# Scores 13 half steps behind the maxima, and their rows copied by two queues, in two narrow attention layers

**Profile.** How to read it: one execution, slowest core, us unless ns; L and a number is a source line. 1 busy time by engine, 2 the same in 40 slices (tenths; PEclk the granted TensorE clock), 3 DMA queues, 4 the chain that set the end, 5 groups by cost and what they waited for, 6 DMA issues and landing times. The chain is left out here.

```text
span 1598.6 us, 30039 instructions
## 1 busy us (share of the span) xinstructions
PE 1384.1 (87%) x10374; PEld 746.0 (47%) x10382; DVE 1062.1 (66%) x3274; ACT 779.0 (49%) x1105; POOL 649.2 (41%) x504
## 2 busy tenths in 40 slices
PE   6999888459999999998349999998999489999981
PEld 4444365426666666666223333334677223333331
DVE  4988652266667666664788777763666887777725
ACT  3777633236666566654114555554533135555550
POOL 4766424316676666777642113200600522432000
PEclk8999988759999999999567999999999779999995
DMA  4666644335343243400153334401200122223001
GB/s 155 214 215 214 240 138 144 120 126 211 146 153 119 69 150 146 153 1 1 19 127 74 72 86 100 86 2 46 49 1 1 40 46 44 38 48 61 7 1 30
DMA packets 87992, 147.60 MB, mean 92 GB/s; under 512 B 15875, under 2 KB 61086, under 8 KB 84261
## 3 DMA queue, kind: packets, MB, share of 16 engines
q1 hardware_dynamic: 84510, 116.94, 25.9%
q10 hardware_dynamic: 1824, 25.17, 4.0%
q0 software_dynamic: 1520, 3.68, 0.9%
HBM read 93.66 MB, written 45.11 MB: 87 GB/s over the span
## 5 line engine op out<-in xcount | busy, mean ns | idle before, releaser
L1888 DVE CUSTOM_DVE_ANT_0 a_junk<-a_psM,a_madd 128x512 bf16<-128x512 f32 x512 | 332.0, 683 | 89.4 <-issue 86.6
L1834 ACT ACTIVATE a_probs<-a_psE 128x1024 f32<-128x1024 f32 x256 | 262.3, 1025 | 213.1 <-PE a_psE L1723 212.1
L2289 DVE TENSOR_REDUCE a_mx<-a_psM 128x1 f32<-128x512 f32 x236 | 148.1, 669 | 124.8 <-PE a_psM L2114 124.8
L1723 PE MATMUL a_psE<-a_maddT,res_identb 64*128 64x512 bf16 x1024 | 221.3, 386 | 2.1
L1700 PE MATMUL a_psM<-narrow_k_op,narrow_q_op 57*128 57x512 bf16 (+1 forms) x512 | 153.2, 413 | 43.3 <-DMA narrow_q_op<-a_y_parts 21.2
L2251 ACT ACTIVATE a_probs<-a_psE 128x1024 f32<-128x1024 f32 x128 | 130.9, 1025 | 86.1 <-PE a_psE L2136 82.8
L197 POOL TENSOR_SCALAR res_xn<-res_X,res_mv,n_rstd 128x128 f32<-128x128 f32 x32 | 27.0, 853 | 349.2 <-DVE n_rstd L183 349.2
L1734 PE MATMUL a_psO<-a_probs,narrow_values 128*32 128x256 f32 x2048 | 162.8, 391 | 2.7 <-ACT a_probs L1834 1.1
L2084 POOL TENSOR_TENSOR a_half_sum<-a_probs 128x1024 f32<-128x1024 f32 x64 | 150.7, 2355 | 33.7 <-ACT a_probs L2251 33.5
L2132 PE MATMUL a_psE<-a_qT,a_kT 64*128 64x256 f32 x1024 | 134.2, 382 | 0.0
L2148 PE MATMUL a_psO<-a_probs,a_values 128*64 128x256 f32 x1024 | 124.6, 385 | 0.8 <-ACT a_o_raw L2235 0.8
(11 more groups left out here) (342 smaller groups left out, 2497.0 us busy)
## 6 DMA issues: line engine op xcount, KB each, us to landing
wide_k<-a_k_stage SPq DMA_DIRECT2D x32, 512.0 KB, 3.6
a_k_part<-wide_k SPq DMA_DIRECT2D x64, 256.0 KB, 3.3
wide_v<-a_v_stage SPq DMA_DIRECT2D x24, 512.0 KB, 4.2
a_kT<-wide_k ACTq DMA_DIRECT2D x6, 2048.0 KB, 8.4
a_values<-wide_v ACTq DMA_DIRECT2D x6, 2048.0 KB, 9.0
keys<-a_parts SPq DMA_DIRECT2D x96, 64.0 KB, 2.0
narrow_q_op<-a_y_parts SPq DMA_DIRECT2D x192, 32.0 KB
narrow_k_op<-keys SPq DMA_DIRECT2D x30, 192.0 KB
```

What stands on the lines that cost most here:

```text
L1723: return pe.matmul(psE[s % 2][:, j, :, :], res.identb[group, :], maddT[r][group, s % 2 * 2:s % 2 * 2 + 2, :], start=False, stop=last, skip ...
L1834: act.activation(probs[:, head:head + 2, k:k + 2, :], psE[s % 2][:], ACT.Exp).then_inc(exped, 1)
L1888: dve.tensor_tensor_reduce(junk[j][:], psM[j][:], madd[r][:, t, :], 1.0, -3.0e38, ALU.add, ALU.max, mx[r][:, max_place(h, t):max_place(h, ...
L2289: dve.tensor_reduce(mx[r][:, at:at + 1], max_bank(2 * p + t, j, first), AX.X, ALU.max).then_inc(max_read, 1)
```

**Old kernel.**

| what | value |
|---|---|
| time, median of 3 (lowest, highest) | 1598.42 us (1597.38, 1603.74) |
| the profiled execution: its own time, its span | 1600.32 us, 1598.6 us |
| TensorE busy over the span | 1384.1 us (87%) |
| TensorE busy 955 to 995 us (layer 2), granted clock | 37.82 of 40 us, 1.00 |
| TensorE busy 1360 to 1400 us (layer 3), granted clock | 38.96 of 40 us, 1.00 |
| TensorE busy 835 to 875 us (start of layer 2), granted clock | 35.99 of 40 us, 0.72 |
| TensorE's wait for the first queries, layer 2, layer 3 | 10.5 us, 10.7 us |
| first maxima on TensorE, layer 2, layer 3 | at 827.97 us, at 1273.40 us |
| VectorE's last split of queries, layer 2, layer 3 | ends 827.20 us, 1273.90 us |
| SyncE's issue of one row of maxima, median | 0.635 us |
| GpSimd's masks of one batch in layer 3 | 1359.96 to 1370.00 us |
| a copy of 192 KB issued by GpSimd, issue to landing | 4.6 us |

**Reference program.**

```python
energy = jnp.einsum('bhse,bhke->bhsk', qh, kh) * scale
energy = jnp.where(keep, energy, neg)          # layer 2: a mask tensor per batch, mask[b, q, k]
attn = jax.nn.softmax(energy, axis=-1)         # layer 2: exp(s - max) / (1 + sum)
out = jnp.einsum('bhsk,bhke->bhse', attn, vh)
return out @ Wo.T + bo
x = x + jnp.tanh(g_xattn[3]) * _L3_xattn_ref(...)
```

**Patch.** Slots move forward and the scores follow by 13 half steps, so the loop is three half steps shorter. The maxima's copies and the first batch's queries are split by row group: SyncE issues group 0, GpSimd (the queries: ScalarE) group 1. GpSimd's program becomes one sequence of copies and masks. The four chunks of queries get a buffer each. In layer 3 the bias is spread once to a tile, scaled by the gate, and added to x by GpSimd.

```diff
-        MAX_SLOTS, READ_SLOT, OUT_SLOT, BACK_SLOT, PROJECT_SLOT, V_SLOT = (10, 1), 3, 5, 7, 9, 12
+        LAG = 13
+        MAX_SLOTS, READ_SLOT, OUT_SLOT, BACK_SLOT, PROJECT_SLOT, V_SLOT = (8, 0), 1, 3, 5, 7, 11
+        def scored_now(v, r, s):
+            return (v - 1, (r - 1) % RING, s + HEADS - LAG) if s < LAG else (v, r, s - LAG)
...
+        def maxima_rows(eng, r, half, j, landed):
+            n = HALF // 2
+            for c in range(3):
+                at = j * GROUP_ROWS + rows + c
+                eng.dma_start(q_op[r][at:at + 1, half * n:(half + 1) * n, :].rearrange("o h (t q) -> o (h t) q", q=P),
+                              max_parts[half][j * n * QT:(j + 1) * n * QT, c, :]).then_inc(landed[half], 16)
...
                 def maxima(v, r, half):
                     sp.wait_ge(max_split, (2 * v + half + 1) * n_split)
-                    n = HALF // 2
-                    for c in range(3):
-                        for j in range(2):
...
+                    maxima_rows(sp, r, half, 0, max_in)
                 load_masks(0, 0)
                 load_keys(0, 0)
-                load_queries(0, 0)
+                sp.wait_ge(split, 4)
+                query_rows(sp, 0, 0, 0)
...
             @block.gpsimd
-                for u in range(RING):
+                for u in range(2):
                     masks(u, u, 0, True)
-                with pool.Fori(1, 2) as i:
-                    for r in range(RING):
-                        masks(RING * i + r, r, i, False)
-                for u in range(2 * RING, B):
-                    masks(u, u % RING, u // RING, False)
+                if cfg.q_bias:
+                    pool.wait_ge(bias_tiled, 1)
+                    for t in range(NTILE):
+                        pool.tensor_tensor(res.X[:, t, :], res.X[:, t, :], bias_tile[:], ALU.add).then_inc(bias_added, 1)
+                for v in range(B):
+                    pool.wait_ge(max_split, (2 * v + 1) * n_split)
+                    maxima_rows(pool, v % RING, 0, 1, max_in_other)
+                    if v + 2 < B:
+                        masks(v + 2, (v + 2) % RING, (v + 2) // RING, v + 2 < RING)
+                    pool.wait_ge(max_split, (2 * v + 2) * n_split)
+                    maxima_rows(pool, v % RING, 1, 1, max_in_other)
             @block.tensor
+                if cfg.q_bias:
+                    pe.wait_ge(row_done, 1)
+                    pe.matmul(psX[:, 0:D], res.ones[0:1, :], bias_row[:], start=True, stop=True).then_inc(bias_spread, 1)
...
-                            pe.matmul(y, res.ones[0:1, :], bias_row[:], start=True, stop=False)
-                        last = pe.matmul(y, AT[:, t * P:(t + 1) * P], wo[:], start=not cfg.q_bias, stop=True)
+                        last = pe.matmul(y, AT[:, t * P:(t + 1) * P], wo[:], start=True, stop=True)
...
                 def score(w, r, s, first):
                     if s % HALF == 0:
-                        pe.wait_ge(max_in[s // HALF], 96 * (w + 1))
+                        pe.wait_ge(max_in[s // HALF], 48 * (w + 1))
+                        pe.wait_ge(max_in_other[s // HALF], 48 * (w + 1))
...
-                    for s in range(HEADS):
+                    for s in range(HEADS if take_max else LAG):
+                        w, at, es = scored_now(v, r, s)
...
             @block.scalar
+                act.wait_ge(split, 4)
+                query_rows(act, 0, 0, 1)
+                if cfg.q_bias:
+                    act.wait_ge(bias_spread, 1)
+                    act.activation(bias_tile[:], psX[:, 0:D], ACT.Copy, scale=res.gates[:, cfg.gate:cfg.gate + 1]).then_inc(bias_tiled, 1)
```

More of the change, by code:

```diff
@@ L1508, in narrow_attention @@
         k_op, q_op, values, wq, wv, wo = nb.k_op, nb.q_op, nb.values, nb.wq[cfg.keys], nb.wv[cfg.keys], nb.wo[cfg.keys]
-        bias_row, bqs = ph.sb("bias_row", [1, D]), ph.sb("bqs", [P, 1])
-        y = [ph.sb(f"y{i}", [P, CHUNK]) for i in range(2)]
+        bias_row, bqs, bias_tile = ph.sb("bias_row", [1, D]), ph.sb("bqs", [P, 1]), ph.sb("bias_tile", [P, D])
+        bias_spread, bias_tiled, bias_added = ph.sem("bias_spread"), ph.sem("bias_tiled"), ph.sem("bias_added")
+        y = [ph.sb(f"y{i}", [P, CHUNK]) for i in range(NCHUNK)]
         y_rest = ph.sb("y_rest", [P, CHUNK])
@@ L1547, in narrow_attention @@
         max_turned, max_split = ph.sem("max_turned"), ph.sem("max_split")
-        max_in = [ph.sem(f"max_in{i}") for i in range(2)]
+        max_in, max_in_other = ([ph.sem(f"{n}{i}") for i in range(2)] for n in ("max_in", "max_in_other"))
         v_made, v_out = ph.sem("v_made"), ph.sem("v_out")
@@ L1553, in narrow_attention, with query_rows @@
         pad_taken, pad_mixed = ph.sem("pad_taken"), ph.sem("pad_mixed")
-        MAX_SLOTS, READ_SLOT, OUT_SLOT, BACK_SLOT, PROJECT_SLOT, V_SLOT = (10, 1), 3, 5, 7, 9, 12
-        STATS_SLOT = PROJECT_SLOT - 1
-        n_split = 4
+        LAG = 13
+        MAX_SLOTS, READ_SLOT, OUT_SLOT, BACK_SLOT, PROJECT_SLOT, V_SLOT = (8, 0), 1, 3, 5, 7, 11
+        def scored_now(v, r, s):
+            return (v - 1, (r - 1) % RING, s + HEADS - LAG) if s < LAG else (v, r, s - LAG)
+        STATS_SLOT = LAG - B + 1
+        n_split = 4
+        def query_rows(eng, u, r, j):
+            n, b = u // 2, u % 2
+            for part, (first, end) in enumerate(RUNS):
+                for c in range(first, end):
+                    at = j * GROUP_ROWS + c * HEAD_E
+                    eng.dma_start(q_op[r][at:at + HEAD_E], y_parts[n][j * GROUP_ROWS:(j + 1) * GROUP_ROWS, part, b * S:(b + 1) * S]).then_inc(loaded[r], 16)
         def steps(eng, step):
@@ L1591, in load_queries @@
                 def load_queries(u, r):
[L1592 to L1595, removed]
-                            for j in range(2):
-                                at = j * GROUP_ROWS + c * HEAD_E
-                                sp.dma_start(q_op[r][at:at + HEAD_E], y_parts[n][j * GROUP_ROWS:(j + 1) * GROUP_ROWS, part, b * S:(b + 1) * S]).then_inc(loaded[r], 16)
+                    sp.wait_ge(split, 4 * (u // 2) + 4)
+                    for j in range(2):
+                        query_rows(sp, u, r, j)
                 def maxima(v, r, half):
                     sp.wait_ge(max_split, (2 * v + half + 1) * n_split)
-                    n = HALF // 2
-                    for c in range(3):
[L1605 to L1608, removed]
+                    maxima_rows(sp, r, half, 0, max_in)
                 load_masks(0, 0)
                 load_keys(0, 0)
-                load_queries(0, 0)
+                sp.wait_ge(split, 4)
+                query_rows(sp, 0, 0, 0)
                 load_masks(1, 1)
@@ L1686, in project @@
                         y = psX[:, t * P:(t + 1) * P]
-                        if cfg.q_bias:
-                            if t == 0:
-                                pe.wait_ge(row_done, 1)
-                            pe.matmul(y, res.ones[0:1, :], bias_row[:], start=True, stop=False)
-                        last = pe.matmul(y, AT[:, t * P:(t + 1) * P], wo[:], start=not cfg.q_bias, stop=True)
+                        last = pe.matmul(y, AT[:, t * P:(t + 1) * P], wo[:], start=True, stop=True)
                     last.then_inc(projected, 1)
@@ L1703, in turn_maxima @@
                 def turn_maxima(v, r, half):
+                    if cfg.q_bias and r == 0 and half == 0:
+                        pe.wait_ge(bias_tiled, 1)
                     pe.wait_ge(max_read, (v * HEADS + (half + 1) * HALF) * QT)
@@ L1740, in step @@
                 def step(v, r, turn, inner=False):
-                    take_max, take_exp, finish = inner or v < B, inner or v >= 1, inner or v >= 2
-                    before, first = (r - 1) % RING, not inner and v <= 1
+                    take_max, after_first, finish = inner or v < B, inner or v >= 1, inner or v >= 2
                     if take_max:
-                        if first and v == 0:
+                        if not inner and v == 0:
                             pe.wait_ge(nb.first_keys, 16 * n_keys)
@@ L1746, in step @@
                         pe.wait_ge(loaded[r], 16 * (n_loads * (turn + 1) - (n_keys if r == 0 else 0)))
-                    if take_exp:
-                        pe.wait_ge(masked, v * 2)
+                    if after_first:
                         pe.wait_ge(v_out, 2 * v)
-                    for s in range(HEADS):
+                    for s in range(HEADS if take_max else LAG):
+                        w, at, es = scored_now(v, r, s)
+                        take_exp = after_first or s >= LAG
+                        first = not inner and v == (0 if s >= LAG else 1)
@@ L1751, in step @@
                         if take_exp:
-                            score(v - 1, before, s, first)
-                            mask(before, s, 0, 0, False)
-                            mask(before, s, 1, 1, False).then_inc(half_masked, 1)
+                            if es == 0:
+                                pe.wait_ge(masked, 2 * (w + 1))
```

(41 more changed lines are left out.)

**Outcome.** Change in run time: +7.2%.

The changed kernel takes 1717.53 us (median of 4, 1709.15 to 1721.22) against 1599.42 us: a ratio of 1.0724, 95% interval 1.0702 to 1.0747. It is slower by 7%. Its profiled execution took 1709.15 us with a span of 1707.3 us, 108.7 us longer than the span before; it is the quickest of the four.

What follows compares the result with a forecast made beforehand. TensorE was taken to set the pace, busy 38 to 39 of every 40 us inside both layers. The terms summed as 1598 + 96 + 5 + 10 - 16 = 1693 us; the prediction was 1690 us, range 1650 to 1722.

Steps and rivals of the forecast that it cites:

- the sum: Whole kernel: 1598 us before, plus 96, 5 and 10 us of losses, minus 16 us of gains, giving 1693 us.
- the main cause: GpSimd's new order: mask of batch v+2 built between both halves' maxima of batch v; 96 us in layer 2, 10 in layer 3.
- The chain of a batch in layer 2: Layer 2, GpSimd's second-half rows: SyncE copies, mask transfer, mask builds, own copies; about 22 us after the split.
- TensorE's idle time ahead of the second half's scores: Layer 2: 16 us in each of six batches, about 96 us; layer 3: 10 us in all.
- five waits of 2 us for the mask builds: Layer 3: 10 us of mask building starts after the previous exponentials; 2 us in each of five batches, 10 us.
- the late rows: Second half's rows delayed by GpSimd's order: 96 us idle in layer 2, 10 in layer 3, 5 of lower clock.
- The lower clock: Layer 2, after each of six batches' idle time: a few more us from a lower clock, 5 us in the sum.
- The gains of the shorter loop, the dropped bias matmuls and the earlier queries: Layer ends overlapping the first batch, 7 us; layer 3 bias passes gone, 8 us; first queries, 1 us; 16 us.
- The first queries by two queues: First queries come up to 4 us sooner, but VectorE splits four chunks until about then; counted as 1 us.

**Why the prediction was right, and where it was short.**

The prediction was 1690 us with a range of 1650 to 1722, slower; 1717.53 us were measured. The direction and the main cause held; the middle was 27 us too low, and a wait of TensorE for ScalarE had no term in the sum. That the time still lies in the range, 4.5 us under its upper end, is in part luck, as some misses cancel.

The main cause, shown: in layer 2, GpSimd's rows of the second half wait behind a mask whose transfer SyncE requests only after its own rows of that half, and TensorE idles 88.7 us in six batches. With that transfer requested one batch earlier and nothing else changed, the kernel took 1618.3 us, 99 us less, and that idle time was gone. With the second half's rows issued ahead of the mask builds it took 1609.19 us.

Step by step:

- The chain of a batch in layer 2, from the split of the second half's maxima to the landing of GpSimd's rows, was put at 22 us: 2 us of SyncE's copies, 8.2 us of transfer, 7.3 us of builds, 3 to 6 us of GpSimd's copies. One batch of the trace shows 22.3 us: mask requested 2.1 us after the split, builds begun 6.0 us later, copies issued 7.4 us after that, and 6.8 us from the first issue until TensorE goes on. The transfer was shorter than taken and the copies longer, and the two misses cancelled.
- TensorE's idle time ahead of the second half's scores was put at 96 us in layer 2 and 10 us in layer 3; the trace has 88.7 and 10.2 us. In layer 2 TensorE came to the rows 7.4 us after the split, not 6, because it had itself been held for 1.7 us on the way. In layer 3 the total is luck: five waits of 2 us for the mask builds were forecast, and there were four of 0.25 to 3.58 us. In the longest of them the builds made GpSimd's rows only 2.2 us later than SyncE's, but the rows then took 4.3 to 7.3 us to land, where the median is 1.7 us. By estimate no wait would have been left at the median. With the rows ahead of the builds the waits of layer 3 went.
- The hold of 1.7 us is what the prediction missed. ScalarE's copy of a batch's outputs moved from half step 3 to half step 1, TensorE's products with the values of the next batch, which wait for it, from half step 4 to half step 1. Before, the copy came one half step ahead of its first waiter; now both stand in the same one, and TensorE waits 1.7 us in 14 batches, 23.5 us. The sum had nothing for it. Most of it hid behind the late rows: with the copy one half step earlier and nothing else changed the kernel took 1711.73 us, 5.8 us less, which is within the spread of the runs. With the rows on time the same step gave 19.6 us (1609.19 to 1589.62 us).
- The lower clock was put at 5 us and cost about 11. Moving the rows ahead of the mask builds took 108.3 us off the kernel. By the traces 96.2 us of that is the idle time ahead of the scores (98.9 to 2.7 us), and TensorE's busy time in the two layers fell by 11.3 us (538.6 to 527.3 us) for the same number of matmuls, with the granted clock in layer 2 up from 0.84 to 0.94.
- The gains of the shorter loop, the dropped bias matmuls and the earlier queries were put at 16 us. With both waits taken out, the kernel takes 1589.62 us, 12.6 us less than the kernel before, which took 1602.22 us when it ran again beside it. Layer 3 then takes 290.4 us (1258.83 to 1549.27), 10.4 less, and layer 2 288.7 us (816.66 to 1105.38), 4.1 less. The first queries by two queues gave about 1 us in layer 2, as forecast: TensorE's wait for them fell from 10.5 to 7.6 us, but VectorE was still splitting, and its first maxima came 13.9 us after the start of the projection, where it had been 15.0. In layer 3 the spread of the bias now holds TensorE until VectorE has made the bias row, and TensorE's first scores for the maxima come 16.5 us after the projection's start, where it had been 14.9: a cost that the sum left out.
- Added up, the late rows cost 108.3 us against 111 in the sum (idle time and clock), as too much idle time and too cheap a clock cancel. The wait for ScalarE's copy, priced with the rows on time, cost 19.6 us against nothing, the gains were 3.4 us smaller, and the kernel before ran 4.2 us above the 1598 us of the sum. That is the 24.5 us from the sum of 1693 us to 1717.53 us.

The Trainium skill, page "TensorE: Matmul & The Clock Gate", section "Part 1: The HAM clock gate", says that an idle array drops to 1.2 GHz and a busy one runs at 2.4 GHz. The traces agree: the granted clock between 928 and 976 us, in layer 2, was 1.00 before the change and 0.82 with the long waits.

**What to carry to other kernels.**

When copies move to another engine's queue, read that engine's whole program in order: what stands between two copies, and what that waits for, now delays the copies too. When slots shift, check the distance from each producer to its first waiter, not only that all slots moved; a distance of zero half steps cost 1.7 us a batch. And a wait that lies inside a longer chain shows its price only once the longer chain is gone: taking it out gave 19.6 us without that chain, and with it 5.8 us, within the spread of the runs.

**What the runs showed of the hardware.**

The instructions with which GpSimd issues a row take 0.52 us each, SyncE's 0.635 us (medians in the changed kernel), so GpSimd was not the slower issuer here. From issue to landing GpSimd's rows took 1.7 us in the median but up to 7.3 us, in the changed kernel (the last line is of GpSimd's copies):

```profile
L1591 SPq DMA_DIRECT2D narrow_q_op<-a_max_parts x96: 634/635/683, 838.7 to 1641.2; - x96
L1591 POOL DMA_DIRECT2D narrow_q_op<-a_max_parts x96: 521/521/642, 839.0 to 1641.1; - x96
...
DMA to landing us min/median/max: 1.5/1.7/7.3
```

The slowest were in layer 3: three rows issued from 1498.90 us on landed after 4.3, 5.4 and 7.3 us, while SyncE issued six copies of keys from 1498.76 us and twelve of queries from 1501.49 us. In layer 2 three rows issued from 963.24 us on, beside twelve copies of queries (955.68 to 965.95 us), took 2.3 to 5.6 us. With the rows ahead of the masks the longest landing was 3.9 us. That the copies of keys and queries held the rows up is argued from that overlap, and no run isolates it. The Trainium skill, page "DMA: Bandwidth & Descriptors", section "Issuing engines are not separate DMA queues", says that transfers of all issuing engines share the same 16 DMA engines and interleave, so a second issuer saves only issue time. The trace agrees on the issue time: three rows took SyncE 2.00 us, where six took it 4.04 us in the kernel before.
